# Loading the q blocks after the last gathered rows, and the last dense chunk before the last main chunk

### What is the reference?

```python
h = relu(layernorm(x))                       # (12500, 64)
msg = concat([h[src], edge_attr_16]) @ W1 + b1   # per edge: a gather of rows
msg = gelu(msg) @ W2 + b2
agg = segment_sum(msg, dst, 12500)
u = concat([h, agg]) @ W3 + b3               # per node
u = gelu(layernorm_eps1e6(u) * ln_scale + ln_bias)
out = x + u + h
```

### Which lines change?

The wait in front of the five q loads gets one more condition: the rows of the last main chunk must have landed. The closing dense chunk moves from place 625 to place 624, and the last main chunk from 624 to 625, in the host's layout of the edges and on every engine. So that the dense chunk's rows are there one place earlier, burst 9 of the last round moves from place 9 to place 8, and its fifth pick from place 10 to place 9. The order of the gathers is not changed, nor any amount of work.

```diff
--- before.py
+++ after.py
@@ -51,8 +51,8 @@
 TURN = 2
 TD = 7
 BURSTS = [[0], [1], [2], [3, 4], [5], [6], [7, 8], [9], [10], [11, 12], [13]]
-LAST_BURSTS = [[0], [1], [2], [3], [4], [5], [6], [7], [8], [9], []]
-LAST_PICKS = {3: 0, 4: 1, 6: 2, 8: 3, 10: 4}
+LAST_BURSTS = [[0], [1], [2], [3], [4], [5], [6], [7], [8, 9], [], []]
+LAST_PICKS = {3: 0, 4: 1, 6: 2, 8: 3, 9: 4}
 BANKS = [5, 6, 7, 5, 6, 7, 6]
 FAR_TARGETS = {0: (1, 2), 4: (1, 8), 5: (0, 0), 6: (0, 1)}
 SPARED = {d: (t, ahead) for t, (ahead, d) in FAR_TARGETS.items()}
@@ -96,7 +96,7 @@
     PRE = MAINS - SLOTS * RAW - STEPS * S
     SUPER0 = PRE0 + PRE
     MAIN0 = SLOTS * RAW + PRE
-    FINAL = NCH - 1
+    FINAL = NCH - 2
     LANE = A1 * G
     PADDED = P * LANE
     PIECES = 2
@@ -112,7 +112,7 @@
     Q = max(d for d in range(1, P + 1) if NCH % d == 0)
     QS = NCH // Q
     SHIFT = W.bit_length() - 1
-    assert SUPER0 + SUPER * S == FINAL and PRE >= STEPS and PRE % 2 == 0 and RAW == NB and NJ % (2 * BJ) == 0 and NJ % FJ == 0
+    assert SUPER0 + SUPER * S - 1 == FINAL and PRE >= STEPS and PRE % 2 == 0 and RAW == NB and NJ % (2 * BJ) == 0 and NJ % FJ == 0
     assert QS <= 8 and NCH <= 2 * BANK and PADDED >= N and G * H <= BANK and HALVES[-1][1] == A1
 
     table = nc.dram_tensor("table", (PADDED, H), F32, kind="Internal").ap()
@@ -654,6 +654,7 @@
 
             sp.wait_ge(sp_list_landed, 16 * S + 16)
             sp.wait_ge(burst_done, HB * S + LAST_HB)
+            sp.wait_ge(rows_landed[ring(MAIN0 + STEPS - 1)], full_before(S - 1, STEPS - 1, True) * (16 * T) + 16 * T)
             for i in range(FB):
                 load_q(i)
 
@@ -904,6 +905,8 @@
                     d = step_at(p)
                     if d is None:
                         dense_message(s, super_place(p))
+                    elif last and p == SUPER - 1:
+                        dense_message(S, super_place(p))
                     else:
                         message(super_main(s, d), ring(MAIN0 + d), super_chunk(s, p), super_place(p), False)
                     if d == 0:
@@ -915,7 +918,7 @@
                 super_round(s)
             super_round(S - 1, last=True)
             act.wait_ge(act_list_landed, 16 * S + 16)
-            dense_message(S, 0)
+            message(super_main(S - 1, STEPS - 1), ring(MAIN0 + STEPS - 1), NCH - 1, 0, False)
 
             def gelu(i):
                 act.wait_ge(shifted, i + 1)
@@ -1129,10 +1132,12 @@
                     d = step_at(p)
                     if p + 1 == TURN:
                         dense_edge_part(s, super_place(TURN))
+                    elif last and p + 1 == SUPER - 1:
+                        dense_edge_part(s + 1, super_place(p + 1), far=False)
                     elif p + 1 < SUPER:
                         super_edge_part(s, step_at(p + 1), super_place(p + 1))
                     elif last:
-                        dense_edge_part(s + 1, 0, far=False)
+                        super_edge_part(s, STEPS - 1, 0)
                     else:
                         super_edge_part(s + 1, 0, 0)
                     first, end = end, load_end(super_chunk(s, p))
@@ -1143,7 +1148,7 @@
             with pe.Fori(0, S - 1) as s:
                 super_round(s)
             super_round(S - 1, last=True)
-            windows(0, FINAL, load_first(FINAL), load_end(FINAL))
+            windows(0, NCH - 1, load_first(NCH - 1), load_end(NCH - 1))
 
 
             def updates(g):
@@ -1557,6 +1562,8 @@
                         nc.vector.memset(rows[:, SLOTS, GAP], 0.0).then_inc(gap_zero, 1)
                     if p + 1 == TURN:
                         dense_argument(s, c + 1, super_place(TURN))
+                    elif last and p + 1 == SUPER - 1:
+                        dense_argument(s + 1, FINAL, super_place(p + 1), far=False)
                     elif p + 1 < SUPER:
                         super_argument(s, step_at(p + 1), c + 1, super_place(p + 1), last)
                     elif not last:
@@ -1566,15 +1573,15 @@
                     move(rel_c, first)
                     turn_hots(s, p, True, last, last)
                     if last and p + 1 == SUPER:
-                        dense_argument(s + 1, FINAL, 0, far=False)
+                        super_argument(s, STEPS - 1, c + 1, 0, last)
                     add_window(base, 0, first)
                     more_windows(rel_c, first, base, end)
 
             with dve.Fori(0, S - 1) as s:
                 super_round(s)
             super_round(S - 1, last=True)
-            first, base, end = load_ranges(FINAL)
-            rel_c = rel[:, FINAL * T:(FINAL + 1) * T]
+            first, base, end = load_ranges(NCH - 1)
+            rel_c = rel[:, (NCH - 1) * T:NCH * T]
             one_hot(rel_c)
             move(rel_c, first)
             add_window(base, 0, first)
@@ -1627,7 +1634,7 @@
     dense = 51
     pre = chunks - RAW * (SLOTS + 1) - (dense - 1) * (2 * SLOTS + 1) - 1
     side = [(r + 1) * (SLOTS + 1) - 1 for r in range(RAW)]
-    side += [RAW * (SLOTS + 1) + pre + b * (2 * SLOTS + 1) + TURN for b in range(dense - 1)] + [chunks - 1]
+    side += [RAW * (SLOTS + 1) + pre + b * (2 * SLOTS + 1) + TURN for b in range(dense - 1)] + [chunks - 2]
     main = [c for c in range(chunks) if c not in set(side)]
     src_c = src.reshape(chunks, T * P)
     raw_c, own = src_c[side[:RAW]], src_c[side[RAW:]]
```

### What does the profiler show before the change?

The page is one execution under the profiler, slowest core; times in us unless marked ns, Lnnn a source line. Parts: engine busy times, 40 slices in busy tenths (PEclk is TensorE's granted clock), DMA queues, the critical chain, the costliest instruction groups (busy, mean ns, idle before and its releaser), DMA issues.

```text
span 3448.2 us, 91503 instructions
## 1 busy us (share of the span) xinstructions
PE 3046.4 (88%) x18145; PEld 2652.3 (77%) x18146; DVE 2045.1 (59%) x4167; ACT 1622.3 (47%) x7189; POOL 2546.0 (74%) x2694
## 2 busy tenths in 40 slices
PE   3556689999999999999999999999999999999985
PEld 2344578888888888888888888888888888888875
DVE  5532256666665666666666666666666666666654
ACT  3221235555555554555554545554545455545422
POOL 7777777777777777777777777777777777777770
PEclk8555699999999999999999999999999999999995
DMA  7233312222222222222222122222222222222223
GB/s 201 67 72 77 79 40 45 45 44 45 44 45 44 45 44 45 44 45 44 45 44 45 44 45 44 45 44 45 44 45 44 45 44 45 44 45 44 45 53 59
DMA packets 218672, 178.27 MB, mean 52 GB/s; under 512 B 92327, under 2 KB 162089, under 8 KB 218374
## 3 DMA queue, kind: packets, MB, share of 16 engines
q0 software_dynamic: 86160, 90.86, 14.1%
q1 hardware_dynamic: 130765, 86.67, 9.6%
q10 hardware_dynamic: 1702, 0.24, 0.0%
HBM read 161.22 MB, written 16.31 MB: 51 GB/s over the span
## 4 chain that ended last, share of the span: by engine, by line
POOL 56%; issue 21%; PE 13%; DMA 3%; DVE 3%; ACT 1%; DVEq 1%; ACTq 1%; POOLq 1%; SPq 0%
POOL rows L699 54%; PE psum L1077 8%; DMA rows<-table,turn_idx 2%; PE psum L1045 2%; POOL table_T L689 2%; PE psum L1153 1%; DVE lane_hot L1374 1%; PE psum L1001 1%; ACT cols L799 1%; DVEq L1323 1%; ACT msg L834 1%; ACTq L387 0%; DMA table_T<-in_x,side_all 0%; DMA rows<-table,idx 0%; ACTq L795 0%
## 5 line engine op out<-in xcount | busy, mean ns | idle before, releaser
L699 POOL DMA_INDIRECT rows<-table,turn_idx x2302 | 2172.6, 944 | 702.1 <-issue 695.1
L1077 PE MATMUL psum<-lanes,lane_hot 128*128 128x448 f32 x9940 | 2263.7, 381 | 148.1 <-DVE lane_hot L1374 133.6
L1077 PEld LDWEIGHTS psum<-lanes,lane_hot 128*128 128x128 f32 x9940 | 1879.2, 190 | 420.7 <-DVE lane_hot L1374 184.5
L799 ACT ACTIVATE cols<-table_T,parity 128x1 f32 x6400 | 1236.1, 280 | 674.3 <-issue 674.3
L1374 DVE TENSOR_TENSOR lane_hot<-key,psum 128x896 fp32r<-128x896 int32 x710 | 769.0, 1083 | 13.8 <-PE psum L1077 11.8
L834 ACT ACTIVATE msg<-rows 128x320 f32<-128x320 f32 x564 | 264.2, 468 | 829.4 <-DVE rows L1286 532.7
L1045 PEld LDWEIGHTS psum<-hot,msg 128*65 128x65 f32 x6250 | 488.6, 146 | 197.6 <-DVE hot L1306 139.0
L1045 PE MATMUL psum<-hot,msg 128*65 128x64 f32 x6250 | 502.4, 231 | 106.4 <-DVE hot L1306 99.9
L1286 DVE TENSOR_TENSOR rows<-rows,psum 128x320 f32<-128x320 f32 x364 | 175.2, 481 | 578.5 <-DMA rows<-table,turn_idx 439.2
L1306 DVE TENSOR_TENSOR hot<-dst_all,psum 128x320 f32<-128x320 f32 x625 | 302.0, 483 | 153.5 <-issue 123.8
L699 POOL DMA_INDIRECT rows<-table,idx x318 | 310.5, 976 | 99.2 <-issue 94.5
(11 more groups left out here) (141 smaller groups left out, 687.7 us busy)
## 6 DMA issues: line engine op xcount, KB each, us to landing
rows<-table SPq DMA_DIRECT2D x5600, 0.2 KB
rows<-table,turn_idx POOLq DMA_INDIRECT x2302, 2.4
edge<-in_edge_t SPq DMA_DIRECT2D x100, 200.0 KB
key<-key_dram SPq DMA_DIRECT2D x51, 256.0 KB
rows<-table ACTq DMA_DIRECT2D x800, 0.2 KB
key<-key_dram SPq DMA_DIRECT2D x51, 192.0 KB
rows<-table,idx POOLq DMA_INDIRECT x318
parity<-parity_dram SPq DMA_DIRECT2D x100, 32.0 KB
```

The costliest lines, as they stand in the source:

```text
L699: nc.gpsimd.indirect_dma_start(out=rows[:, k, t * H:(t + 1) * H], out_offset=None, in_=table[0:N, :], in_offset=bass.IndirectOffsetOnAxis( ...
L799: one = nc.scalar.activation(cols[:, e:e + 1], table_T[:, bass.ds(node, 1)], ACT.Copy, scale=parity[:, e:e + 1])
L1077: last = nc.tensor.matmul(ps_dense[t][:, 0:G * H], lane_hot[half][:, a - lo, :], lanes[:, a, piece, :], start=(a == 0 and piece == 0), sto ...
```

### How fast was the old version?

| what | value |
|---|---|
| time, median of 3 | 3454.33 us (3447.77 to 3454.96) |
| profiled execution, its own time | 3450.0 us |
| its span | 3448.2 us |
| PE busy | 3046.4 us (88%) |
| POOL busy | 2546.0 us (74%) |
| DVE busy | 2045.1 us (59%) |
| chain that ended last, POOL L699 | 54% of the span |
| chain that ended last, PE L1153 | 2% of the span |
| PEclk, last of 40 slices | 5 tenths |

### Faster or slower?

New time over old: 0.9974, so close to no change.

| what | before | after |
|---|---|---|
| median | 3454.11 us (9 runs, 3447.77 to 3455.39) | 3445.62 us (9 runs, 3443.71 to 3446.16) |
| profiled execution, its own time | 3450.0 us | 3445.65 us |
| its span | 3448.2 us | 3443.8 us |
| start of the last gather | 3358.02 us | 3362.32 us |
| from there to the argument of the last main chunk | 8.39 us | 2.46 us |

The ratio of the times is 0.9974, with a 95% interval of 0.9966 to 0.9983: 8.5 us less, where the interval allows 5.9 to 11.7. The "argument" of a chunk is VectorE's addition of its rows and its edge part, the first step that needs the gathered rows.

A forecast was written before the change was run, and what follows sets the result against it. Gathers set the pace until the last gather; from there to the first update matmul, 5.9 us from the rows and 2.9 from the order make 8.8 us, giving 3445.3 us, with 8 chances in 10 for 3439 to 3450.

The forecast's parts named there:

- Late rows: Last gather to last main chunk's argument: with q loads held back, rows at 3360.50 in place of 3366.41, 5.9 us saved.
- A shorter way behind them: Last argument to update matmuls: only the last main chunk's own window left behind the argument, 2.9 us saved from the order.
- The fit into the wait: Before the last argument: the dense chunk's argument, GELU and one-hot fit into the wait for the last rows.
- The loads in their new place: Behind the last rows: q loads start at 3360.5, take 14.8 us; first block near 3366, last far ahead of its use.
- The updates stay at half clock: Update matmuls: the same 46.13 us at half clock expected, since the idle time before them is shortened, not closed.
- The strongest way to the other side: Last gather: late rows are its own trait, loads start at 3366.4, first addition 3 us later, 3457 us; slower given 0.03.

### Why was the prediction right?

The prediction was 3445.3 us and the time is 3445.62 us. The two savings that it adds up, 5.9 and 2.9 us, give 3445.5 from the 3454.33 us it started from; the stated figure is 0.2 lower with no term for it. An agreement to 0.3 us is in part luck: the interval of the gain is 5.9 to 11.7 us, and the same kernel on another chip gained 8.4 us by its median and 9.3 us by its trace. The argument of a chunk, below, is VectorE's addition of gathered rows and edge part.

**Late rows, 5.9 us.** It was predicted that the last main chunk's rows come late because the loads of the five q blocks keep the DMA engines busy at the same time, and that the chunk's argument would start about 2.48 us after its last gather once the loads are held back. It started after 2.46 us (8.39 before). This is the main cause of the gain, shown alone: with nothing but the wait in front of the loads, the rows landed in 2.44 us and the kernel took 3441.58 us against 3447.45 on the same chip, 5.9 us less. With nothing but the new order, the loads again overlapped the last gathers and the rows again took 8.03 us. The runs show that the loads in flight are the cause; that it is the DMA engines they share, and not something behind them, is argued from those engines' busy share (0.97 in the kernel before).

**A shorter way behind them, 2.9 us.** It was predicted that only the last main chunk's own window is left behind the last argument, and the rest fits into the wait. From the last argument to the first update matmul it is 5.20 us (7.99 before), so 2.8 us, and 4.75 us when the same kernel ran on another chip. The order alone gave 3443.87 against 3447.45 us, 3.6 us less, with an interval that reaches down to nothing; behind the last gather its trace shows 3.5 us. The term was right within the spread of single executions, 0.45 us.

**The fit into the wait was closer than the prediction assumed.** It took for granted that the dense chunk's work is done when the last rows land, and did not price the burst of one-hot matmuls that moves one place forward. In the profiled execution that burst had to wait 2.08 us for its one-hot, which now stands behind an argument, and then took 4.57 us (3.25 us for the last burst before), with a granted clock of 0.50, the 1.2 GHz level, from 3356 to 3358 us. The next chunk's argument came 3.48 us after its last gather (2.48 before), but by the profile it waited for its rows and not for the burst; why they were late there is open. VectorE had 0.23 us to spare when the last rows landed. On the other chip the burst took 3.11 us and 1.27 us were to spare. What the tight fit may have cost is the difference behind it: 5.20 us from the last argument to the updates here, 4.75 there, and 4.74 with the order alone changed, where 6.81 us were to spare. No run isolates it.

**The loads in their new place cost nothing.** They start with the last argument (3364.83 us) and the DMA engines are busy with them until about 3380 us. The first addition, at 3374.95 us, waited 5.75 us for TensorE and not for a load, and from the first update matmul to the end of the span it is 73.81 us (73.80 before). With only the loads held back, too, the first addition waited 5.75 us for TensorE.

**The updates stay at half clock.** The 200 matmuls that apply the aggregate's weights took 46.11 us (46.13 before). The granted clock was still 1.00 from 3362 to 3364 us and 0.51 from 3366 to 3368, before they began at 3369.99, and 0.50 while they ran; the shorter idle time did not keep it up, as was expected.

**The strongest way to the other side** was that the late rows are a trait of the very last gather, for 3457 us. The 2.44 us with the loads alone held back rules it out.

**How the loads hold the gathers up.** The gathers go in one DMA queue and the loads in another. With the loads started 2.3 us ahead of the last gather, rows took 8.05 us beside 5,120-byte packets and 6.26 us beside 2,560-byte ones (4.78 in another kernel with these). In the kernel before, the gathers' queue all but stops for 2.75 and 2.00 us, and with half packets for 1.00 us at a time, while 90 to 117 load packets pass. The Trainium skill ("DMA: Bandwidth & Descriptors", section "Queues, rings and completion order") says that a DMA engine takes turns between its queues and changes only at the end of a packet; what it calls a packet is a group of descriptors, typically about 9 to 17. The profile counts each row of a load as a packet (725 packets carry the 3.2 MB of loads, 625 of them rows of 5,120 bytes). The trace agrees that the gathers rest while several rows pass, though with fewer at a time: over 16 DMA engines 108 and 90 load packets are about 7 and 6 for each, an estimate from the counts. The delay did not halve with the packet (5.6 us above an undisturbed landing, 3.8 and not 2.8). Half packets also meant 20 smaller loads in place of 10, so whether the turn goes by packets or by loads is open, and so is what sets the number of pauses.

### What carries over to other kernels?

Where a bulk load becomes free to go just as the last small gathers of the critical chain are issued, look at the gather's issue-to-use time there and one step earlier: the jump, here from 2.5 to 8.4 us, is what waiting with the load can be worth, if its data are needed only later. Here a start 1.4 us nearer to the last gather gave back only 0.3 us, and waiting for the rows themselves gave back all of it. When a chain ends in a wait for data, put the work that doesn't need them ahead of it, and check how much time the engine that does it has to spare.

### What did the runs show of the hardware that had not been expected?

- The delay of the gathers is nearly the same whether the loads start 4.64, 3.73 or 2.29 us ahead of the last one: 8.03, 8.39 and 8.05 us from its start to its use.
- Beside the loads the gathers' queue does not run slower but stops and goes: in the kernel before, 4 packets in 2.75 us, 32 in 1.50, 3 in 2.00, then 90 in 4.00, with the DMA engines 97% busy in the last of these. That fits a delay that hardly depends on the lead.
- The spans of two profiles differed by 4.4 us where the medians differed by 8.5. The rest had built up over some fifty identical rounds. A change of a quarter of a per cent is read from a common event near the place of the change, not from the spans.
